# Eight-core transformer kernel: the second bank of x2, and the order of the convolution's taps

## The diff under test

TensorE transposes x2 a second time, into a bank of its own (`x2_vec_bank`) whose edges VectorE has cleared, in the place of a filler matmul between the two first transposes. VectorE's first-convolution taps read that bank and add up in SBUF, where they read `x2F` and added up in a bank. Tap (0, 4) goes from TensorE to VectorE, and ScalarE scales taps (2, 0) and (2, 1) ahead of the gelu of output 3. The product that swaps the pairs of `q_bias` moves behind TensorE's last sums, and its copy from VectorE to ScalarE. Aside from the convolution, the means and variances lie in two rows of `mv` (and of `rmv`, not shown), and the router's statistics take their epsilon as one more count for the aggregate, set once by GpSimd, and lose two operations of VectorE.

```diff
-PE2 = [(0, 0), (0, 1), (0, 2), (0, 3), (0, 4), (3, 0), (3, 1), (3, 2)]
-VEC2 = [(1, 2), (1, 3), (1, 4), (2, 2), (2, 3), (2, 4), (3, 3), (3, 4)]
-POOL2 = {0: [(1, 0), (1, 1)], 3: [(2, 0), (2, 1)]}
+PE2 = [(0, 0), (0, 1), (0, 2), (0, 3), (3, 0), (3, 1), (3, 2)]
+VEC2 = [(1, 2), (1, 3), (1, 4), (0, 4), (2, 2), (2, 3), (2, 4), (3, 3), (3, 4)]
+POOL2 = {0: [(1, 0), (1, 1)], 2: [(2, 0), (2, 1)]}
...
-        mv = sb("mv", [P, T, 2])
+        mv = sb("mv", [P, 2, T])
...
-                nc.vector.bn_aggr(mv[:, t, :], st[eps][:, t, :]).then_inc(steps.sem, 1)
+                nc.vector.bn_aggr(mv[:, :, t], st[eps][:, t, :]).then_inc(steps.sem, 1)
...
-                nc.gpsimd.tensor_tensor(rs[:, t:t + n], mv[:, t:t + n, 1], minus_half[:, 0:n], ALU.pow).then_inc(steps.sem, 1)
+                nc.gpsimd.tensor_tensor(rs[:, t:t + n], mv[:, 1, t:t + n], minus_half[:, 0:n], ALU.pow).then_inc(steps.sem, 1)
...
-        conv_bank, c2_bank, vec_bank = [bank[5], bank[0]], bank[6:8], bank[1]
+        conv_bank, c2_bank, vec_bank, x2_vec_bank = [bank[5], bank[0]], bank[6:8], bank[1], bank[7][:, 0:N + 2 * PAD]
...
             pe.wait_ge(kv_kept, 1)
-            turn(pe, conv_pe, x2_t, turn_bank, x2_vec, warm=kv_w_bank[0])
+            turn(pe, conv_pe, x2_t, turn_bank, x2_vec)
+            for t in range(T):
+                mm = nc.tensor.transpose(x2_vec_bank[:, PAD + t * P:PAD + (t + 1) * P], x2_t[:, t, :], ident)
+            mm.then_inc(conv_pe.sem, 1)
             q_shifted(range(L // 2, L))
...
+            pe.wait_ge(conv_vec.sem, conv_vec.after("tap1", TAPS - 1))
             for n, (j, k) in enumerate(PE2):
                 pe.wait_ge(conv_act.sem, conv_act.after(f"gelu{j}"))
                 for t in range(T):
                     nc.tensor.matmul(c2_bank[t][:, 0:D], c1F[:, j, t * P + k:t * P + k + P], diag2[:, n, :],
                                      start=(n == 0), stop=False)
 
-            pe.wait_ge(conv_vec.sem, conv_vec.after("q_bias"))
-            nc.tensor.matmul(q_bias_bank[:, L:2 * L], late[:, LATE["swap"]], q_bias[:, 0:L], start=True, stop=True).then_inc(q_biased, 1)
             pe.wait_ge(conv_pool.sem, conv_pool.after("tap2", len(pool2) - 2))
             for t in range(T):
                 nc.tensor.matmul(c2_bank[t][:, 0:D], c2P[:, tile(t)], ident, start=False, stop=False)
             pe.wait_ge(conv_vec.sem, conv_vec.after("both"))
             for t in range(T):
                 nc.tensor.matmul(c2_bank[t][:, 0:D], c2F[:, 1, tile(t)], ident, start=False, stop=True).then_inc(conv_pe.sem, 1)
+            nc.tensor.matmul(q_bias_bank[:, L:2 * L], late[:, LATE["swap"]], q_bias[:, 0:L], start=True, stop=True).then_inc(q_biased, 1)
             pe.wait_ge(conv_act.sem, conv_act.after(f"gelu{GELU_ORDER[-1]}"))
...
-                src = c1F[:, j, inner] if j == C1_POOL else (conv_bank[C1_PE.index(j)] if j in C1_PE else vec_bank)[:, 0:N]
+                src = conv_bank[C1_PE.index(j)][:, 0:N] if j in C1_PE else c1F[:, j, inner]
                 nc.scalar.activation(c1F[:, j, inner], src, ACT.Gelu, bias=col("c1_b", j)).then_inc(conv_act.sem, 1)
...
             split_tern(0)
+            act.wait_ge(q_biased, L + 1)
+            nc.scalar.copy(q_bias[:, L:2 * L], q_bias_bank[:, L:2 * L]).then_inc(conv_act.sem, 1)
             handed(0, conv_act, conv_pe, conv_vec)
 
 
             act.wait_ge(set_pool.sem, set_pool.after("offset"))
-            act.wait_ge(conv_vec.sem, conv_vec.after("q_bias_sw"))
+            act.wait_ge(conv_act.sem, conv_act.after("q_bias_sw"))
...
-                after("stats", T - 1)
-                dve.wait_ge(set_pool.sem, set_pool.after("eps4"))
-                nc.vector.scalar_tensor_tensor(out=rst[:, :, 8], in0=rst[:, :, 2], scalar=1e-6 * R, in1=rst[:, :, 5],
-                                               op0=ALU.add, op1=ALU.add).then_inc(route_vec.sem, 1)
-                after("spread")
-                nc.vector.tensor_scalar(rst[:, :, 2:6:3], rst[:, :, 2:6:3], 0.0, None, ALU.mult).then_inc(route_vec.sem, 1)
-                after("cleared")
-                for t in range(T):
-                    nc.vector.bn_aggr(rmv[:, t, :], rst[:, t, :]).then_inc(route_vec.sem, 1)
+                dve.wait_ge(set_pool.sem, set_pool.after("eps5"))
+                for t in range(T):
+                    after("stats", t)
+                    nc.vector.bn_aggr(rmv[:, :, t], rst[:, t, :]).then_inc(route_vec.sem, 1)
...
+            dve.wait_ge(moe_p, STEPS)
+            for at in (0, PAD + N):
+                nc.vector.memset(x2_vec_bank[:, at:at + PAD], 0.0).then_inc(x2_edges, 1)
...
-            for t in range(T):
-                dve.wait_ge(conv_act.sem, conv_act.after("x2F", t))
-            dve.wait_ge(set_pool.sem, set_pool.after("x2pad"))
+            dve.wait_ge(conv_pe.sem, conv_pe.after("T_vec"))
+            dve.wait_ge(set_pool.sem, set_pool.after("pads"))
+            dve.wait_ge(x2_edges, 2)
             for k in range(TAPS):
-                c1, w = vec_bank[:, 0:N], col("c1_w", C1_VEC * TAPS + k)
+                c1, w = c1F[:, C1_VEC, PAD:PAD + N], col("c1_w", C1_VEC * TAPS + k)
                 if k == 0:
-                    nc.vector.tensor_scalar(c1, x2F[:, 0:N], w, None, ALU.mult).then_inc(m.sem, 1)
+                    nc.vector.tensor_scalar(c1, x2_vec_bank[:, 0:N], w, None, ALU.mult).then_inc(m.sem, 1)
                 else:
                     dve.wait_ge(m.sem, m.after("tap1", k - 1))
-                    nc.vector.scalar_tensor_tensor(out=c1, in0=x2F[:, k:k + N], scalar=w, in1=c1,
+                    nc.vector.scalar_tensor_tensor(out=c1, in0=x2_vec_bank[:, k:k + N], scalar=w, in1=c1,
                                                    op0=ALU.mult, op1=ALU.add).then_inc(m.sem, 1)
...
+            last = (len(VEC2) - 1) % 2 * N
             dve.wait_ge(m.sem, m.after("tap2", len(VEC2) - 1))
-            nc.vector.tensor_tensor(c2F[:, 1, :], vec_bank[:, N:2 * N], c2F[:, 0, :], ALU.add).then_inc(m.sem, 1)
-
-            dve.wait_ge(q_biased, L + 1)
-            nc.vector.tensor_copy(q_bias[:, L:2 * L], q_bias_bank[:, L:2 * L]).then_inc(m.sem, 1)
+            nc.vector.tensor_tensor(c2F[:, 1, :], vec_bank[:, last:last + N], c2F[:, 0, :], ALU.add).then_inc(m.sem, 1)
...
-            nc.gpsimd.memset(rstat[0][:, :, 6:8], 0.0).then_inc(set_pool.sem, 1)
-            for eps in (1e-5, 1e-12):
-                nc.gpsimd.memset(st[eps][:, :, 6:8], 0.0).then_inc(set_pool.sem, 1)
-                nc.gpsimd.memset(st[eps][:, :, 8:9], eps * D).then_inc(set_pool.sem, 1)
+            for stats, m2 in ((st[1e-5], 1e-5 * D), (st[1e-12], 1e-12 * D), (rstat[0], 1e-6 * R)):
+                nc.gpsimd.memset(stats[:, :, 6:8], 0.0).then_inc(set_pool.sem, 1)
+                nc.gpsimd.memset(stats[:, :, 8:9], m2).then_inc(set_pool.sem, 1)
```

More of the change, by code:

```diff
@@ L185, in build @@
         hn = sb("hn", [P, T, R])
-        rstat = (sb("rst", [P, T, 9]), sb("rmv", [P, T, 2]), sb("rrs", [P, T]))
+        rstat = (sb("rst", [P, T, 9]), sb("rmv", [P, 2, T]), sb("rrs", [P, T]))
         hT = sb("hT", [R, N])
@@ L261, in build @@
         w3_scaled = sem("w3_scaled")
-        set_pool = Steps(sem("set_pool"), *[(name, 1) for name in ("mean_of", "half", "eps4", "eps0", "eps1", "eps2", "eps3", "ones", "pads", "x2pad", "warm",
+        set_pool = Steps(sem("set_pool"), *[(name, 1) for name in ("mean_of", "half", "eps0", "eps1", "eps2", "eps3", "eps4", "eps5", "ones", "pads", "x2pad", "warm",
                                                                    "offset", "centred")])
@@ L275, in build @@
         route_act = Steps(sem("route_act"), ("gelu", 1), ("lead", 1), ("wT", 1))
-        route_vec = Steps(sem("route_vec"), ("stats", T), ("spread", 1), ("cleared", 1), ("aggr", T), ("norm", T), ("best", T), ("which", T),
+        route_vec = Steps(sem("route_vec"), ("stats", T), ("aggr", T), ("norm", T), ("best", T), ("which", T),
                           ("less", 1), ("whichf", 1), ("first", T), ("apart", T), ("both", T), ("twice", T), ("weight", 1),
@@ L281, in build @@
         moe_y, moe_acc = sem("moe_y"), sem("moe_acc")
-        diags = sem("diags")
+        diags, x2_edges = sem("diags"), sem("x2_edges")
         x2_vec = Steps(sem("x2_vec"), *norm_steps())
@@ L286, in build @@
         pool2 = [at for j in GELU_ORDER for at in POOL2.get(j, ())]
-        conv_pe = Steps(sem("conv_pe"), ("T", T), ("tap1", len(C1_PE)), ("sum", T), *handed_pe(0))
+        conv_pe = Steps(sem("conv_pe"), ("T", T), ("T_vec", 1), ("tap1", len(C1_PE)), ("sum", T), *handed_pe(0))
         conv_act = Steps(sem("conv_act"), ("x2F", T), ("tap", TAPS),
                          *[x for j in GELU_ORDER for x in ((f"gelu{j}", 1), *((f"tap{at}", 1) for at in POOL2.get(j, ())))],
-                         *handed_act(0))
-        conv_vec = Steps(sem("conv_vec"), ("tap1", TAPS), ("q_bias", 1), ("tap2", len(VEC2)), ("both", 1), ("q_bias_sw", 1),
+                         ("q_bias_sw", 1), *handed_act(0))
```

(9 more changed lines are left out.)

## What the kernel has to compute

```python
def _L1_attn_ref(x, conv1_w, conv1_b, conv2_w, conv2_b, ln0_g, ln0_b, Wq, bq, ...):   # x: 256 x 128 on a core
    h = x.transpose(0, 2, 1)
    h = conv1d_grouped(h, conv1_w, conv1_b, c)    # 5 taps, 4 output channels j for each of 128 channels
    h = gelu(h)
    h = conv1d_grouped(h, conv2_w, conv2_b, c)    # 5 taps of each of the 4, summed
    h = h.transpose(0, 2, 1)
    h = layernorm(h + x, ln0_g, ln0_b)
    for i in range(4):
        h = linear_attention(h, Wq[i], bq[i], ...)
    ...
```

## The kernel as it stood

| | us |
|---|---|
| median of 3 runs | 128.78 |
| lowest of the runs | 128.23 |
| the profiled execution | 128.48 |
| its span on the slowest core | 126.7 |
| TensorE busy | 119.0 (94%) |
| VectorE busy | 89.0 (70%) |
| ScalarE busy | 75.6 (60%) |
| GpSimd busy | 42.5 (34%) |

### Profiler output for the unedited kernel

How to read it: one execution, slowest core, us unless ns; L and a number is a source line. 1 busy time by engine, 2 the same in 40 slices (tenths; PEclk the granted TensorE clock), 3 DMA queues, 4 the chain that set the end, 5 groups by cost and what they waited for, 6 DMA issues and landing times.

```text
span 126.7 us, 2587 instructions; the slowest of 8 cores (125.6 to 126.7 us)
## 1 busy us (share of the span) xinstructions
PE 119.0 (94%) x892; PEld 111.3 (88%) x892; DVE 89.0 (70%) x294; ACT 75.6 (60%) x189; POOL 42.5 (34%) x68
## 2 busy tenths in 40 slices
PE   6899999999999999999998999999999997999980
PEld 6798899999999999978896878889798996999970
DVE  0068366343999989965777989999998987886022
ACT  4351956656567369668791867778592922873220
POOL 6043549953673400023754424050323051000011
PEclk9999999999999999999999999999999999999998
DMA  4999994734499997000000000000000000000001
GB/s 67 223 316 305 369 311 170 244 83 175 138 301 272 334 327 290 0 0 3 5 3 0 0 0 3 0 5 0 3 0 0 5 0 0 0 0 5 0 0 41
DMA packets 2463, 12.66 MB, mean 100 GB/s; under 512 B 273, under 2 KB 657, under 8 KB 2194
## 3 DMA queue, kind: packets, MB, share of 16 engines
q1 hardware_dynamic: 2450, 12.49, 31.8%
HBM read 12.36 MB, written 0.13 MB: 99 GB/s over the span
## 4 chain that ended last, share of the span: by engine, by line
PE 85%; DVE 4%; DMA 3%; issue 2%; ACT 2%; POOL 1%; POOLq 0%
PE bank L469 11%; PE bank L368 11%; PE bank L373 10%; PE bank L369 10%; PE bank L378 5%; PE bank L597 4%; PE bank L628 3%; DMA first<-in_first 3%; PE bank L604 3%; PE bank L572 3%; PE bank L362 2%; PE bank L653 2%; PE bank L681 2%; PE bank L687 1%; PE bank L654 1%
## 5 line engine op out<-in xcount | busy, mean ns | idle before, releaser
L356 POOL TENSOR_TENSOR rs<-mv,minus_half 128x1 f32<-128x1 f32 (+1 forms) x18 | 10.7, 603 | 55.3 <-DVE mv L332 55.3
L810 ACT ACTIVATE g<-bank,router 128x256 f32<-128x256 f32 x32 | 15.1, 473 | 13.9 <-PE bank L373 13.9
L1103 DVE SCALAR_TENSOR_TENSOR p<-bank,router,g 128x256 f32<-128x256 f32 x32 | 15.3, 478 | 11.0 <-ACT g L810 9.4
L1325 POOL TENSOR_TENSOR w1lo<-expert,w1hi 128x512 fp32r<-128x512 f32 x14 | 17.7, 1286 | 10.5 <-ACT w1hi L756 10.4
L368 PE MATMUL bank<-x1hi,w1hi 128*128 128x256 f32 x64 | 20.8, 324 | 0.4 <-ACT x1hi L762 0.4
L469 PE MATMUL bank<-expert,p 128*128 128x128 f32 x128 | 19.5, 277 | 0.0
L373 PE MATMUL bank<-x1lo,w1hi 128*128 128x256 f32 x64 | 18.3, 285 | 0.0
L369 PE MATMUL bank<-x1hi,w1lo 128*128 128x256 f32 x64 | 18.2, 284 | 0.0
L469 PEld LDWEIGHTS bank<-expert,p 128*128 128x128 f32 x128 | 17.0, 191 | 0.2
L378 PE MATMUL bank<-mean_of 128*128 128x128 f32 x98 | 15.6, 305 | 1.0 <-POOL rst L1305 1.0
L378 PEld LDWEIGHTS bank<-mean_of 128*128 128x128 f32 x98 | 14.4, 223 | 1.0 <-POOL rst L1305 1.0
(11 more groups left out here) (209 smaller groups left out, 283.8 us busy)
## 6 DMA issues: line engine op xcount, KB each, us to landing
expert<-in_expert SPq DMA_DIRECT2D x7, 768.0 KB, 9.2
tern<-in_tern SPq DMA_DIRECT2D x1, 2816.0 KB, 20.2
att_w<-in_att_w SPq DMA_DIRECT2D x1, 1536.0 KB, 10.7
late<-in_late SPq DMA_DIRECT2D x1, 887.5 KB, 16.0
expert<-in_expert SPq DMA_DIRECT2D x1, 512.0 KB, 6.1
first<-in_first SPq DMA_DIRECT2D x1, 256.0 KB, 3.7
second<-in_second SPq DMA_DIRECT2D x1, 256.0 KB, 4.0
expert<-in_expert SPq DMA_DIRECT2D x1, 256.0 KB, 7.1
```

The costliest lines, as they stand in the source:

```text
L356: nc.gpsimd.tensor_tensor(rs[:, t:t + n], mv[:, t:t + n, 1], minus_half[:, 0:n], ALU.pow).then_inc(steps.sem, 1)
L810: nc.scalar.activation(g[:, s % 2, :], gate_bank[s % 2][:, 0:N], ACT.Gelu_apprx_tanh, bias=router[:, at:at + 1]).then_inc(moe_gelu, 1)
L1103: nc.vector.scalar_tensor_tensor(out=p[:, e % 2, j, :], in0=up_bank[s % 2][:, 0:N], scalar=router[:, at:at + 1], in1=g[:, s % 2, :], op0=A ...
L1325: nc.gpsimd.tensor_tensor(w1lo[:, e % W1SETS, half], expert[:, e % SLOTS, EXPERT["w1"]][:, half], w1hi[:, e % W1SETS, half].bitcast(F32), ...
```

## Measured

Run time went down by 0.55%.

| | before | after |
|---|---|---|
| median, us | 128.47 | 127.69 |
| lowest, us | 128.23 | 127.48 |
| profiled span of the slowest core, us | 126.7 | 125.7 |
| TensorE busy, us | 119.0 | 117.2 |
| VectorE busy, us | 89.0 | 88.4 |

The ratio of after to before is 0.9945, with a 95% interval of 0.9923 to 0.9968: a gain of 0.71 us by the ratio (0.41 to 0.99). Each kernel ran seven times; one run of each was slow (141.55 and 140.99 us) and is left out of the ratio, though not of the medians. The median of before is that of more runs than in the table ahead of the prediction, so it differs a little.

A forecast was written before the change was run, and what follows sets the result against it. TensorE's gapless matmul row was taken to set the convolution's end; the tap (0.45 us) and the swap (0.12) leave it, so 128.48 - 0.57 = 127.9 us, in 8 of 10 cases between 127.3 and 128.8.

The forecast's parts named there:

- One tap: TensorE's convolution row: tap (0, 4), two of sixteen matmuls, leaves for VectorE, saving 3.57 / 8 = 0.45 us.
- the swap of `q_bias`: TensorE's convolution row: its 66.33 to 66.45 entry, 0.12 us, moves to where TensorE waits for VectorE's residual anyway.
- nothing else becomes later than TensorE: Convolution: what leaves TensorE's row counts, as long as no other engine becomes later than it.
- the filler's: Transposes of x2 on TensorE: second transposes replace a filler during ScalarE's x2F copy, should not delay first tap at 58.20.
- VectorE's sum: VectorE's convolution taps: one more, about 0.42 us, starting about 0.3 us earlier; sum ends 65.4 to 65.9, read about 66.4.
- The feared way to a loss: VectorE's taps slower from bank to SBUF; sum reaches TensorE about 0.8 us after 66.4, a 0.2 us loss, 128.7 us.
- It waits for nothing: TensorE at output 3: gelu, behind two products of 0.90 us together, ends near 64.1; output 0's taps last until 64.6.
- the router's two operations and the layout of the means: Router and statistics: two operations fewer and the means' layout lie beside TensorE's work, counted as nothing.

## Afterwards

### Why the prediction was right, and which of its terms were mis-sized

**What it said.** The convolution is bound by TensorE's unbroken row of matmuls. One tap (0.45 us) and the swap of `q_bias` (0.12) leave the row, nothing else becomes later than TensorE, and the time falls by 0.57 us to 127.9. Measured were 127.69 us and a gain of 0.71 by the ratio of 0.9945 (0.9923 to 0.9968); the traces have the convolution's stage, from TensorE's first product with the centred matrix to VectorE's first residual add behind the convolution, 0.81 us shorter on every core (12.74 to 11.93). The measured time alone could not have told 0.57 from 0.81; the traces do. The path was right; two terms, the swap's and the filler's, were too small.

**The main cause: TensorE's row is shorter.** With the tap alone given back to TensorE the stage grew by 0.45 us, with the swap alone put back by 0.23, with the filler matmul between the transposes of x2 alone put back by 0.14. These are 0.82 us together, against 0.81 measured for the whole.

**The tap** was sized right: 3.57 / 8 = 0.45 us.

**The swap was mis-sized,** 0.12 us against 0.23. The swap is a product of a matrix of 128 x 128, which is loaded, with four columns. The prediction took its entry in the chain of waits, 66.33 to 66.45, which runs from the end of the matmul before it to its own end. The taps, with 128 columns, go by at 0.111 us for each instruction, and the swap, two instructions on four columns, held the next product's load back by 0.23: this row goes at the pace of its weight loads, not of the columns. The trace of before had it to be read, in the loads (PEld) of the swap and of the two sums behind it:

```profile
66.05 0.30 PEld L608 LDWEIGHTS bank<-q_bias,late 128*128 128x128 f32 x2
66.28 0.53 PEld L611 LDWEIGHTS bank<-second,c2P 128*128 128x128 f32 x4
...
66.72 0.53 PEld L614 LDWEIGHTS bank<-second,c2F 128*128 128x128 f32 x4
```

From 66.05 to 66.28 it is the same 0.23. In the chain the other half stood in the group right behind the swap: it took 0.55 us, where its four instructions at 0.111 make 0.45. At 256 columns it is no longer so: the first taps take 4.51 / 20 = 0.226 us for each instruction, with loads of the same size. No run changed the size of the swap's load, so a fixed time for each instruction up to 128 columns would have the same cost here. The Trainium skill, "TensorE: Matmul & The Clock Gate", section "LDWEIGHTS (loading the stationary operand)", gives a load's time as its columns over 1.2 in nanoseconds, however many rows it has: an estimate of 107 ns for the swap matrix's 128 columns. The trace agrees by the spacing of the loads, 0.111 us; the record of a single load is longer, 0.19 us, and overlaps the next. It also has loads of one row of 128 columns at 0.185 us, and of 128 rows of 64 columns at 0.112, so a load's record goes by its columns.

In its new place the swap cost nothing: the stretch behind the stage kept its length (59.45 us before, 59.47 after).

**The transposes:** the prediction said that the second transposes, in the place of the filler, would not delay the first tap. They did not, but that fell short: with the filler out, ScalarE's second copy to x2F began 0.14 us sooner, and the first tap came earlier, at 3.55 us of the stage where it had been 3.68. The prediction put this term at zero.

**VectorE's sum:** its first tap was said to come 0.3 us earlier and came 0.64 earlier (3.93 to 3.29 us of the stage). Its last sum was forecast to end between 65.4 and 65.9 on the clock of the trace before. It ended 10.72 us into the stage, 65.23 on that clock, earlier than the range. The tap that VectorE took over, counted at 0.42 us, cost its sum nothing: with that tap back on TensorE the sum ended at 10.72 as well, since VectorE then waited 0.33 us for the gelu of output 2. The other side of the comparison was misread: the prediction had TensorE read the sum at 67.00 before and about 66.4 after, from an entry of the chain, but the load that takes it in begins at 66.72 in the rows above, and after the change at 65.91 on the same clock. A sum as late as the range allowed, 65.9, would have had no room; the earlier start left 0.68 us. The feared way to a loss, slower taps from the bank, did not come: a tap took 0.484 us with the bank as source and SBUF as target, against 0.490 from SBUF into a bank.

**"It waits for nothing" is true, but for a reason that the prediction did not see.** It counted that the gelu of output 3 could move behind two products, because TensorE is busy with output 0 for long enough, with 0.5 us between 64.1 and 64.6. After the change that gelu ended 9.35 us into the stage and the load that reads its output began at 9.61, 0.26 later. That margin is the bank's doing. With VectorE's taps read from x2F again, all else as after the change, VectorE's own sum was still in time by 0.46 us, but the gelu of output 1, the first in ScalarE's line, came later, the gelu of output 3 with it (9.88), and TensorE waited: the stage grew by 0.32. With the products also put back behind that gelu, TensorE waited for GpSimd's sum instead, and 0.12 us of that stayed. So the bank brings nothing by VectorE's end; it protects the shortened row from two later waits. The other order of products and gelu brings nothing: put back alone, with the bank in place, it left the stage at 11.93 us, and without the bank it is the new order that costs (12.25 us against 12.05).

**Outside the convolution** the prediction counted nothing for the router's two operations and the layout of the means. The stretch behind the stage kept its length within 0.02 us. In the one ahead, where the router's operations lie, the medians differ by 0.03 us but the cores by up to 1.25 (41.29 to 42.54 us after the change), so an effect of a few tenths there is neither shown nor excluded. No run isolated these edits.

### What to carry to other kernels

On a row of fp32 matmuls that runs without a gap, each with a load of 128 columns of its own and no more than 128 columns to multiply, count what leaves it in weight loads, not in the columns of the product or in an entry of the chain: here the swap of four columns cost as much as a full tile. When the binding engine's row gets shorter, go through every operand that it reads and compare the time at which it is ready with the new time at which its load wants it. Two operands that had been early enough before were late here: the gelu of output 3 as soon as the bank was undone, and GpSimd's sum as soon as the order was put back as well. A part of a change can be worth nothing alone and still be needed for another part's gain, so undo it with the rest in place before judging it.

### What the runs showed of the hardware that was not expected

In a row of fp32 products that each load 128 columns of their own, a product with a right-hand side of four columns is no cheaper than one with 128: its two instructions took 0.23 us, against 0.22 for two instructions of the taps (0.111 each), while two with 256 columns took 0.45 (0.226 each). VectorE's tap with a bank as one source and SBUF as target, and with SBUF as one source and a bank as target, took the same within 0.006 us (0.484 and 0.490).
